# One-hot instructions that walk the samples of two tiles in turn

## The edit

Source and destination of the one-hot instruction were each one run of 256 values. Now each is seen as 128 x 2: the inner dimension goes over the two tiles, 128 values (512 bytes) apart, the outer one over the 128 samples of a tile. The same values land in the same places.

```diff
                     for k in range(HK):
-                        last = nc.vector.tensor_scalar(onehot[0:PK, h % NO, k, :], block_no[0:PK, h // NO, :],
-                                                       float((h % NO) * HK + k), None, ALU.is_equal)
+                        last = nc.vector.tensor_scalar(
+                            onehot[0:PK, h % NO, k, :].rearrange("p (t s) -> p s t", t=TS),
+                            block_no[0:PK, h // NO, :].rearrange("p (t s) -> p s t", t=TS),
+                            float((h % NO) * HK + k), None, ALU.is_equal)
                     last.then_inc(s_oh, 1)
```

## The computation

```python
e = jnp.stack([tbl_0[ids[:, 0]], ..., tbl_25[ids[:, 25]]], axis=1)
sd = jnp.einsum('bfd,bd->bf', e, dense)
ss = jnp.einsum('bfd,bgd->bfg', e, e)
z = jnp.concatenate([dense, sd, ss[:, iu, ju]], axis=1)
h = jnp.concatenate([z, dense], axis=1)
h = jnp.maximum(h @ W_top1 + b_top1, 0.0)
h = jnp.maximum(h @ W_top2 + b_top2, 0.0)
y = h @ W_top3
```

## The kernel as it stood

| what | before |
|---|---|
| time, median of 3 runs | 447.06 us |
| the profiled execution's span | 448.0 us |
| TensorE busy, matmul | 378.8 us (85%) |
| VectorE busy | 222.9 us (50%) |
| ScalarE busy | 173.0 us (39%) |
| GpSimd busy | 319.2 us (71%) |
| chain that ended last: GpSimd's gathers | 62% of the span |
| chain that ended last: issue | 20% of the span |
| gather on GpSimd, 304 times | 1041 ns mean, 947 ns median |
| last gather starts at | 412.5 us |
| mean granted clock of TensorE | 0.912 |

### Profiler output for the unedited kernel

How to read it: one execution, slowest core, us unless ns; L and a number is a source line. 1 busy time by engine, 2 the same in 40 slices (tenths; PEclk the granted TensorE clock), 3 DMA queues, 4 the chain that set the end, 5 groups by cost and what they waited for, 6 DMA issues and landing times.

```text
span 448.0 us, 8178 instructions
## 1 busy us (share of the span) xinstructions
PE 378.8 (85%) x2881; PEld 366.2 (82%) x2881; DVE 222.9 (50%) x717; ACT 173.0 (39%) x337; POOL 319.2 (71%) x314
## 2 busy tenths in 40 slices
PE   1486989697998969896999969996999969797966
PEld 1475979597998969796999969896998969796956
DVE  4558378415394236724396236824396146814121
ACT  2346453325233522525334622534334523434222
POOL 5777778777787778777777778777787778776010
PEclk9999699699799969999799969998699969999579
DMA  8997212242224222241234222242224222222010
GB/s 226 205 240 261 54 47 57 64 136 54 53 72 134 55 52 61 63 134 51 52 82 135 53 53 56 67 135 53 53 70 134 53 53 57 66 52 53 0 35 2
DMA packets 19162, 37.30 MB, mean 83 GB/s; under 512 B 6311, under 2 KB 12107, under 8 KB 19020
## 3 DMA queue, kind: packets, MB, share of 16 engines
q0 software_dynamic: 9824, 20.03, 18.0%
q1 hardware_dynamic: 9324, 17.09, 13.4%
HBM read 33.95 MB, written 0.01 MB: 76 GB/s over the span
## 4 chain that ended last, share of the span: by engine, by line
POOL 62%; issue 20%; PE 5%; DMA 4%; SPq 3%; DVE 3%; ACT 1%; POOLq 0%; ACTq 0%
POOL rows L323 62%; DMA gram<-in_tbl 3%; PE ps_g L407 2%; SPq L259 2%; SPq L268 1%; PE ps_g L426 1%; DVE onehot L673 1%; DVE tab_lo L738 1%; PE ps_h L441 1%; DMA z_lo<-gram 1%; PE ps_h L451 1%; DMA rows<-in_tbl,ids_cur 1%; PE ps_t L364 0%; DVE gram L501 0%; DVE w_lo L748 0%
## 5 line engine op out<-in xcount | busy, mean ns | idle before, releaser
L323 POOL DMA_INDIRECT rows<-in_tbl,ids_cur x304 | 316.6, 1041 | 95.3 <-issue 92.0
L407 PE MATMUL ps_g<-vec_t 128*122 128x104 f32 x1024 | 135.2, 300 | 2.9 <-ACT vec_t L529 2.8
L407 PEld LDWEIGHTS ps_g<-vec_t 128*122 128x122 f32 x1024 | 132.6, 216 | 4.5 <-issue 2.1
L384 PE MATMUL ps_t<-onehot,tab_hi 125*128 125x256 f32 x424 | 107.7, 293 | 14.9 <-DVE onehot L673 14.4
L529 ACT COPY vec_t<-ps_t 128x512 f32<-128x512 f32 (+2 forms) x94 | 72.9, 850 | 119.1 <-PE ps_t L384 66.9
L501 DVE COPY gram<-ps_g 26x208 f32<-26x208 f32 x128 | 47.1, 368 | 130.4 <-PE ps_g L407 129.2
L384 PE MATMUL ps_t<-onehot,tab_lo 125*128 125x256 f32 x424 | 105.7, 288 | 0.0
L673 DVE TENSOR_SCALAR onehot<-ids_row 125x256 fp32r<-125x256 f32 x448 | 102.7, 297 | 3.7 <-ACT ids_row L568 3.1
L384 PEld LDWEIGHTS ps_t<-onehot,tab_hi 125*128 125x128 f32 x424 | 83.7, 197 | 16.9 <-issue 14.8
L384 PEld LDWEIGHTS ps_t<-onehot,tab_lo 125*128 125x128 f32 x424 | 83.8, 198 | 0.0
L364 PE MATMUL ps_t<-ident,rows 128*128 128x128 f32 x304 | 45.9, 293 | 39.5 <-DMA rows<-in_tbl,ids_cur 33.3
(11 more groups left out here) (50 smaller groups left out, 232.3 us busy)
## 6 DMA issues: line engine op xcount, KB each, us to landing
ids_row<-in_ids_steps SPq DMA_DIRECT2D x7, 896.0 KB, 5.4
rows<-in_tbl,ids_cur POOLq DMA_INDIRECT x304, 2.6
gram<-in_tbl SPq DMA_DIRECT2D x7, 448.0 KB
z_lo<-gram SPq DMA_DIRECT2D x16, 72.0 KB
early<-in_r_dense_features SPq DMA_DIRECT2D x4, 256.0 KB, 11.9
early<-in_W_top SPq DMA_DIRECT2D x1, 1024.0 KB, 10.6
ids_row<-in_ids_steps SPq DMA_DIRECT2D x1, 768.0 KB, 8.3
gram<-in_W_top SPq DMA_DIRECT2D x1, 512.0 KB
```

Of the source, the lines that this page charges most:

```text
L323: pool.indirect_dma_start(out=rows[:, t, SLOT[f], :], out_offset=None, in_=tables[f], in_offset=bass.IndirectOffsetOnAxis(ap=ids_cur[:, t, ...
L384: last = nc.tensor.matmul(o, tab[0:PK, x + n, b, :], onehot[0:PK, part, k, :], start=(b == 0 and tab is tab_hi), stop=(b == NK - 1 and tab ...
L407: last = nc.tensor.matmul(ps_g[g % 2][0:GM, n // GB, (n % GB) * Q * GC:(n % GB + 1) * Q * GC], vec_t[:, t, jj].rearrange("p q v -> p (q v) ...
```

## Forecast, written ahead of the run

GpSimd's gathers bound the kernel, TensorE close behind. Lookups end 6.4 us later, the wait hides 4.8, so a step grows 1.6 us; seven steps give 11 us, plus a little at the start: 459 us, between 441 and 495.

## Timing with the edit

The edit cost 16.6% of the run time.

The changed kernel takes 524.12 us (median of 4 runs, 518.75 to 526.49) where the kernel before takes 447.06: a ratio of 1.166, interval 1.157 to 1.175. It is 77.1 us slower. The experiments were timed later, in two rounds; their ratios are against the kernel before as it ran in the same round, 451.32 us for the first four and 448.89 us for the last two.

What follows compares the result with a forecast made beforehand.

Steps and rivals of the forecast that it cites:

- GpSimd's gathers are the chain and TensorE is close behind: Whole kernel: 304 gathers run end to end on GpSimd; TensorE waits only 33.3 us in all for gathered rows.
- VectorE holds a gather off for 3 us once a step: During the run of 40 one-hots: the gather under way takes 3.92 us where the next takes 0.94.
- a slower one-hot would no longer handle several values at once: VectorE's one-hots: the new walk costs them handling more than one value at a time, 458 ns each instead of 297.
- the gathers may win these 3 us a step: GpSimd's gathers: may gain 3 us a step, but TensorE's wait for them hides only 4.8 us of its later lookups.
- The price of the one-hot: VectorE's run of 40 one-hots: 386 ns apart instead of 225, so 15.4 us instead of 9.0.
- TensorE's lookups, forecast to be the new limit: TensorE's lookups use one-hots as they come: end 6.4 us later, so a step grows by 1.6 us.

## Review

### Why the prediction was wrong

Forecast were 459 us, at most 495; measured were 524.12, against 447.06 before. The main cause: writing the one-hots at 512-byte steps makes VectorE's runs of one-hots hold GpSimd's gathers off until the runs end. The gathers are the chain that sets the end, and they took 394.0 us instead of 316.6, 77.4 us more, against 77.1 us measured. With the destination alone walked at these steps the kernel took 523.24 us; with the source alone 454.30.

- **That GpSimd's gathers are the chain and TensorE is close behind: right for the kernel before.** The chain of waits gave the gathers 62% before and 74% after.
- **That VectorE holds a gather off for 3 us once a step: seen, and then used the wrong way round.** The prediction reasoned that a slower one-hot would no longer handle several values at once, and reckoned that the gathers may win these 3 us a step; that they could lose was in no term of its sum. This is the step that failed. The hold grew from 3.9 to between 9.6 and 11.4 us for one gather in each step with a run of 40, and gathers beside runs of 8 were held too. The one-hot did not drop to one value at a time: the next one-hot follows after 237 ns, where a subtraction needs 268 ns for 256 values by its slope alone (1219 ns at 1024 values, 416 ns at 256), and where the same steps written by a comparison of two tensors took 455 ns from start to start. On the condition for the mode that handles two values at a time, the Trainium skill ("VectorE: DVE Perf Modes", section "What auto-detection actually checks") asks that a single source and the destination lie in SBUF with outermost counts that are both even or equal; they are 128 here. The pace measured here agrees.
- **The price of the one-hot: too high in pace.** Forecast were 386 ns from start to start and 15.4 us for the run of 40, up from 225 ns and 9.00 us; measured were 237 ns and 9.71 us. The 225 ns were a mean of two stretches: 202 ns up to the first stop, and then TensorE's 240 ns. TensorE's lookups, forecast to be the new limit, were not: TensorE waited 95.4 us for gathered rows, not 33.3.
- **What was not seen: the run had a stop, and the stop was what let the gather in.** Before, a one-hot followed every 203 ns, faster than TensorE's 240 ns, so after 18 one-hots the ring of four parts was full, the next one-hot came 251 ns later instead of 202, and the gather ended there. (That it was the ring is read from the program's wait and these paces.) At 237 ns there is no such moment. With the old walk and that pace (every second one-hot made by two instructions) a gather was held 9.57 us and the kernel took 497.19 us, 50 us of the 77. With VectorE made to stand still for 0.3 us after every four one-hots of a run of 40, the long holds left the later steps of the changed kernel and it took 475.06 us.
- **The rest comes with the stepped writing itself, and why is not shown.** In runs of 8 the changed kernel holds the gather to the end, 1.9 to 2.8 us; the old walk at the same pace lets most through in 0.94 us. Of the 27 us that the pace leaves, 15 lie there. A one-hot at 512-byte steps lasts 400 ns at 237 ns apart and so overlaps the next by 163 ns, where it was 77 ns before. That this overlap closes the moments between two instructions was my explanation, and one measurement speaks against it: the comparison of two tensors, 607 ns long and 455 apart, overlaps by 152 ns, and in its later runs of 8 all gathers but one took 0.94 to 1.21 us.

The Trainium skill ("SBUF — State Buffer", section "SBUF: two separate sides", on DVE blocking DMA) says that a DMA issued from GpSimd cannot have its descriptors written while VectorE works in a mode with two ports. The holds of 9.6 us agree with it. It also calls the shared ports a lock held for a whole instruction. Here a gather was kept waiting not for one instruction of 0.4 us but through a run of 40.

What stays open is why the old walk lets gathers into most of its runs of 8 but not into the first 3 us of a run of 40, and why one-source one-hots written at 512-byte steps let none into their runs of 8 either. No run here tells that apart.

### What to carry to other kernels

Where GpSimd issues gathers beside a busy VectorE, look for one gather that lasts several times the others and see which VectorE run it ends with: its cost is the length of that run without a stop, not VectorE's busy share. Here a change of VectorE's pace by 34 ns took away the stops and made the hold 2.5 times as long, so compare that pace with that of the engine which frees its buffers. Putting a stop of 0.3 us after every four one-hots made the kernel before 4.1% faster (432.41 us, against 451.32 us in the same round), though VectorE then did the same work later.

### What the runs showed of the hardware that was not expected

- Steps of 512 bytes cost VectorE when it writes and hardly when it reads: a one-hot of 256 values went from 280 to 401 ns with the destination so walked, and to 286 ns with the source.
- The comparison of two tensors, which took 455 ns from start to start and 607 ns each, held a gather 18.3 to 19.9 us in the runs of 40. Whether the second input or the stepped writing did this was not separated. The Trainium skill ("SBUF — State Buffer", section "Who interferes with whom") says that an instruction with two SBUF inputs contends with a GpSimd instruction that reads SBUF; a gather reads its row numbers there. The holds in the runs of 40 fit it; the gathers of 0.94 to 1.21 us in runs of 8 show that such an instruction does not always keep one out.
- A short instruction hides more than it seems: the copy of the dense values, 128 values written at 512-byte steps, mostly lasts 300 to 318 ns but the next follows after 136 ns, as it does for a one-hot of 128 values in a row that lasts 210 ns. The length of an instruction and the pace of a run have to be read apart.
